# Router columns beside the identity in the products that turn token rows

**Trace summary.** One profiled execution on the slowest core, in us unless ns is written; L12 is line 12 of the kernel. 1 busy time (PEld: TensorE's weight loads), 2 busy tenths in 40 slices (PEclk: granted clock), 3 DMA queues, 4 the chain that ended last, 5 costly groups with the idle time before them and its releaser, 6 DMA issues.

```text
span 917.9 us, 14819 instructions
## 1 busy us (share of the span) xinstructions
PE 758.9 (83%) x5102; PEld 672.8 (73%) x5102; DVE 578.6 (63%) x1106; ACT 435.8 (47%) x866; POOL 343.7 (37%) x381
## 2 busy tenths in 40 slices
PE   6827656899999999999999949858997997984576
PEld 6814436778888888888887849857987996983465
DVE  2328772788888888878786624445676667564332
ACT  2247551655555555564644224324663663561343
POOL 2560321333434343434330556772254236126312
PEclk9868775899999999999999979979999999995555
DMA  9852009600000000000001248853245236213000
GB/s 369 314 176 93 24 0 322 229 0 24 1 24 1 24 1 24 1 24 1 2 30 40 92 139 278 278 167 121 92 128 162 87 110 184 81 65 97 24 23 24
DMA packets 63959, 88.91 MB, mean 97 GB/s; under 512 B 5520, under 2 KB 53392, under 8 KB 63888
## 3 DMA queue, kind: packets, MB, share of 16 engines
q1 hardware_dynamic: 57456, 71.00, 22.8%
q0 software_dynamic: 6144, 16.79, 5.8%
q10 hardware_dynamic: 288, 0.17, 0.1%
HBM read 47.05 MB, written 40.89 MB: 96 GB/s over the span
## 4 chain that ended last, share of the span: by engine, by line
PE 50%; POOL 14%; issue 12%; ACT 9%; DVE 8%; DMA 4%; SPq 2%; ACTq 0%; POOLq 0%; DVEq 0%
PE PS L1315 12%; PE PS L1316 11%; PE PS L1317 11%; POOL sorted_x L696 6%; PE PS L1591 6%; POOL picked L710 4%; DMA stage<-in_wst_dram 2%; POOL w2l L644 1%; PE PS L1386 1%; PE PS L1573 1%; ACT gates L805 1%; PE PS L1514 1%; PE PS L1582 1%; PE PS L1536 1%; ACT hh L824 1%
## 5 line engine op out<-in xcount | busy, mean ns | idle before, releaser
L1315 PE MATMUL PS<-xh,w13h 128*128 128x512 f32 x256 | 104.4, 408 | 8.7 <-DVE xl L1090 8.7
L651 POOL TENSOR_TENSOR cnd<-cnd,gates 128x512 f32<-128x512 f32 x16 | 22.8, 1427 | 215.7 <-ACT cnd L805 215.7
L1316 PE MATMUL PS<-xl,w13h 128*128 128x512 f32 x256 | 103.2, 403 | 0.0
L1317 PE MATMUL PS<-xh,w13l 128*128 128x512 f32 x256 | 102.3, 399 | 0.0
L1591 PE MATMUL PS<-hid,whT 128*128 128x64 f32 x512 | 82.4, 315 | 16.5 <-ACT hid L900 15.8
L1591 PEld LDWEIGHTS PS<-hid,whT 128*128 128x128 f32 x512 | 77.3, 231 | 20.8 <-ACT hid L900 20.7
L696 POOL DMA_INDIRECT sorted_x<-ring,slot_of x64 | 63.0, 984 | 59.9 <-DVE slot_of L1171 30.3
L728 POOL TENSOR_TENSOR o<-z,hid 128x128 f32<-128x128 f32 x64 | 32.1, 501 | 139.2 <-ACT hid L900 139.0
L824 ACT ACTIVATE hh<-hbuf 128x512 fp32r<-128x512 f32 x64 | 40.2, 628 | 85.3 <-DVE hbuf L1099 79.6
L1315 PE MATMUL PS<-x1h,w1h 128*128 128x256 f32 x192 | 59.4, 309 | 18.1 <-ACT gates L805 11.5
L1252 DVE SCALAR_TENSOR_TENSOR uz<-th,z 128x64 f32<-128x64 f32 x128 | 32.9, 257 | 60.9 <-ACT th L892 60.9
(11 more groups left out here) (210 smaller groups left out, 2297.8 us busy)
## 6 DMA issues: line engine op xcount, KB each, us to landing
sorted_x<-zero SPq DMA_DIRECT2D x4, 2944.0 KB, 19.6
rows_in<-sorted_x SPq DMA_DIRECT2D x44, 256.0 KB, 3.3
sorted_y<-by SPq DMA_DIRECT2D x44, 256.0 KB, 2.6
stage<-in_wst_dram SPq DMA_DIRECT2D x16, 512.0 KB, 3.3
Xs<-in_xs_dram SPq DMA_DIRECT2D x8, 512.0 KB, 9.8
Tz<-in_tz_dram SPq DMA_DIRECT2D x8, 512.0 KB, 10.7
xT<-in_xt_dram SPq DMA_DIRECT2D x8, 512.0 KB, 8.6
x_rows<-rowbuf SPq DMA_DIRECT2D x16, 256.0 KB, 2.4
```

The lines of the kernel that those rows point to most:

```text
L1315: pe.matmul(o, wh, bh, start=first, stop=False, **kw)
L1316: pe.matmul(o, wh, bl, start=False, stop=False, **kw)
L1317: return pe.matmul(o, wl, bh, start=False, stop=last, **kw)
```

**Timings so far.**

| what | before |
| --- | --- |
| median of 3 runs | 925.99 us (925.15 to 926.07) |
| the profiled execution, its time and its span | 919.69 us, 917.9 us |
| TensorE busy | 758.9 us, 83% |
| VectorE busy | 578.6 us, 63% |
| ScalarE busy | 435.8 us, 47% |
| stretch 200 to 250 us: TensorE, VectorE, ScalarE busy | 48.41, 41.49, 29.91 us |

**Task.**

```python
x = x + L0(x, cond)                        # convolution, scan
x = x + L1(x, cond)                        # gates, two cumulative sums
# L2:
for e in range(N_SHARED):
    h = silu(x_flat @ s_w1[e].T) * (x_flat @ s_w3[e].T)
    shared_out = shared_out + h @ s_w2[e].T
s = sigmoid(concatenate([x_flat, t_flat]) @ W_router.T)
_, topk_idx = top_k(s + router_bias, 2)
gates = s_sel / (sum(s_sel) + 1e-9)
for e in range(N_EXPERTS):
    routed_out = routed_out + (gelu(x_flat @ r_w1[e].T) @ r_w2[e].T) * gates_full[:, e:e + 1]
x = x + (shared_out / 2 + routed_out) / 4
x = x + L3(cond, x)                        # a recurrence over the 64 steps
```

**Patch.** The separate router products are taken out. The identity that turns the rows gets the router's 16 columns (8 of the rounded weights, 8 of the rest) beside it, so that each product that turns rows is 144 columns wide and gives partial logits as well. The two halves of the rows are turned in the second and the third chunk (the last tile: first and second), and copied, logits with them, in the third and the fourth (the last tile: first and second). The logits are added in the fourth chunk (last tile: second), their Sigmoid is taken in the sixth (last tile: third), and the ranks follow. Both halves now use the two banks O together, the first half copied before the second is written.

```diff
+RW = P + 2 * NE
-        ROUTER_AT = 1
+        def rows_chunk(T, r):
+            return r if T == NT - 1 else (1, 2)[r]
+        def kept_chunk(T, r):
+            return r if T == NT - 1 else (2, 3)[r]
+        def logits_chunk(T):
+            return 1 if T == NT - 1 else 3
+        def router_chunk(T):
+            return 2 if T == NT - 1 else 5
...
-                    if T < NT - 1 and c == ROUTER_AT + 2:
+                    if T < NT - 1 and c == SHC - 1:
                         router_math(pool, T, 2)
...
-                act.activation(rowbuf[:, r, :, :].rearrange("p s d -> p (s d)"), PS[:, O[r], :], ACT.Copy)\
+                act.activation(rowbuf[:, r, :, :], PS[:, O[0]:O[1] + 1, 0:2 * P + 2 * NE], ACT.Copy)\
                    .then_inc(rows_kept, 1)
...
-                if c == ROUTER_AT:
+                if c == router_chunk(T):
                     wait(act, logits_ready, T + 1)
                     act.activation(rt[:, 1, :], rt[:, 0, :], ACT.Sigmoid).then_inc(scores_ready, 1)
...
-                if c == 1:
-                    for r in range(2):
+                for r in range(2):
+                    if c == kept_chunk(T, r):
                         keep_rows(T, r)
...
-                wait(dve, router_product, T + 1)
+                wait(dve, rows_kept, 2 * T + 2)
...
-                if c == 0:
+                if c == logits_chunk(T):
                     router_logits(T)
-                if T == NT - 1 and c == ROUTER_AT:
+                if T == NT - 1 and c == router_chunk(T):
                     for third in range(3):
                         router_math(dve, T, third)
-                if T < NT - 1 and ROUTER_AT < c <= ROUTER_AT + 2:
-                    router_math(dve, T, c - ROUTER_AT - 1)
+                if T < NT - 1 and router_chunk(T) < c:
+                    router_math(dve, T, c - router_chunk(T) - 1)
...
-            def router_pe(T):
-                wait(pe, logits_ready, T)
...
+            def turn_rows(T, r):
+                if r == 0:
+                    wait(pe, x_after_shared, 2 * T)
+                if r == 1:
+                    pe.wait_ge(rows_kept, 2 * T + 1)
+                for i in range(2):
+                    q = slice((2 * r + i) * P, (2 * r + i + 1) * P)
                     for k in range(DH):
...
+                        o = PS[:, O[i], k * P:k * P + RW]
+                        pe.matmul(o, xh[:, k, q], identwr[:, k, :], start=k == 0, stop=False, skip_group_check=True)
+                        last = pe.matmul(o, xl[:, k, q], identwr[:, k, :], start=False, stop=k == DH - 1,
+                                         skip_group_check=True)
                 last.then_inc(rows_turned, 1)
...
-                if c == 0:
-                    router_pe(T)
-                    for r in range(2):
+                for r in range(2):
+                    if c == rows_chunk(T, r):
                         turn_rows(T, r)
```

More of the change, by code:

```diff
@@ L144, in layered_blocks_kernel @@
             r4 = sb("r4", [P, 4, 4], f32, o)
-            rowbuf = sb("rowbuf", [P, 2, 2, D], f32, o)
+            rowbuf = sb("rowbuf", [P, 2, 2, 2 * P + 2 * NE], f32, o)
         stage_place = sb("stage_place", [P, 8 * D])
@@ L164, in layered_blocks_kernel @@
             zero = sb("zero", [P, D], f32, o)
-            identr = sb("identr", [P, P], f32r, o)
+            identwr = sb("identwr", [P, DH, RW], f32r, o)
             chosen = sb("chosen", [P, NSEG, NGS, NE], f32, o)
@@ L181, in layered_blocks_kernel @@
         sc = sb("sc", [P, 12])
-        wr2 = sb("wr2", [P, DH, 2, NE], f32r)
         te = sb("te", [P, NT, NE])
@@ L273, in layered_blocks_kernel @@
         x_rest = sem("x_rest")
-        router_product = sem("router_product")
         logit_part = sem("logit_part")
@@ L548, in _ @@
                     dst = x_rows.rearrange("(s t) p d -> t p s d", t=NT)[T, :, 2 * r:2 * r + 2, :]
-                    sp.dma_start(dst, rowbuf[:, r, :, :]).then_inc(rows_saved[r], 16)
+                    for k in range(DH):
+                        sp.dma_start(dst[:, :, k * P:(k + 1) * P], rowbuf[:, r, :, k * RW:k * RW + P])\
+                          .then_inc(rows_saved[r], 16)
                 if T == NT - 2:
@@ L559, in load_row @@
                     for r in range(2):
-                        sp.wait_ge(rows_saved[r], 16 * NT)
+                        sp.wait_ge(rows_saved[r], 16 * DH * NT)
                 sp.dma_start(ring[:, q, :], x_rows[g]).then_inc(row_loaded[q], 16)
@@ L827, in keep_rows @@
                 wait(act, rows_turned, 2 * T + r + 1)
-                wait(act, rows_saved[r], 16 * T)
-                act.activation(rowbuf[:, r, :, :].rearrange("p s d -> p (s d)"), PS[:, O[r], :], ACT.Copy)\
+                wait(act, rows_saved[r], 16 * DH * T)
+                act.activation(rowbuf[:, r, :, :], PS[:, O[0]:O[1] + 1, 0:2 * P + 2 * NE], ACT.Copy)\
                    .then_inc(rows_kept, 1)
@@ L952, in _ @@
             dve.tensor_copy(cl[:, 0, :], PS[0:B, 4, 0:NE]).then_inc(cl_ready, 1)
-            dve.tensor_copy(wr2[:, :, 0, :], wr[:, 0:2, :]).then_inc(router_split, 1)
             dve.wait_ge(cl_ready, 1)
@@ L956, in _ @@
                               op=ALU.subtract).then_inc(cl_ready, 1)
-            dve.wait_ge(router_split, 1)
-            dve.tensor_tensor(out=wr2[:, :, 1, :], in0=wr[:, 0:2, :], in1=wr2[:, :, 0, :].bitcast(f32),
-                              op=ALU.subtract).then_inc(router_split, 1)
             dve.tensor_scalar(sc[:, 6:8], cols[:, 17:19], -1.0, 1.0, ALU.mult, ALU.add)
@@ L1071, in router_logits @@
                 lg = rt[:, 0, :].rearrange("p (g e) -> p g e", g=4)
-                wait(dve, router_product, T + 1)
+                wait(dve, rows_kept, 2 * T + 2)
                 wait(dve, router_step, K_RD * T)
-                xr = PS[:, G, 0:8 * NE].rearrange("p (g s e) -> p g s e", g=4, s=2)
+                xr = rowbuf[:, :, :, P:P + 2 * NE].rearrange("p r i n -> p (r i) n").rearrange("p g (s e) -> p g s e", s=2)
                 dve.tensor_tensor(out=lg, in0=xr[:, :, 0, :], in1=te[:, T, :].unsqueeze(1).broadcast_to([P, 4, NE]),
@@ L1268, in _ @@
             l0_x(NT - 1)
-            dve.tensor_copy(identr[:, :], ident).then_inc(router_split, 1)
+            for k in range(DH):
+                w = identwr[:, k, (1 - k) * P:(1 - k) * P + 2 * NE]
+                dve.tensor_copy(identwr[:, k, k * 2 * NE:k * 2 * NE + P], ident)
+                dve.tensor_copy(w[:, 0:NE], wr[:, k, :]).then_inc(router_split, 1)
+                dve.wait_ge(router_split, 2 * k + 1)
+                dve.tensor_tensor(out=w[:, NE:2 * NE], in0=wr[:, k, :], in1=w[:, 0:NE].bitcast(f32),
+                                  op=ALU.subtract).then_inc(router_split, 1)
             for c in l0_slots(NT):
@@ L1413, in front_pe @@
                     last.then_inc(gate_products, 1)
-            def router_pe(T):
-                wait(pe, logits_ready, T)
-                for s in range(NSEG):
-                    q = slice(s * P, (s + 1) * P)
-                    o = 2 * NE * s
-                    for k in range(DH):
[L1422 to L1435, removed]
+            def turn_rows(T, r):
[5 more added lines that the diff above has]
+                    q = slice((2 * r + i) * P, (2 * r + i + 1) * P)
+                    for k in range(DH):
+                        o = PS[:, O[i], k * P:k * P + RW]
+                        pe.matmul(o, xh[:, k, q], identwr[:, k, :], start=k == 0, stop=False, skip_group_check=True)
+                        last = pe.matmul(o, xl[:, k, q], identwr[:, k, :], start=False, stop=k == DH - 1,
+                                         skip_group_check=True)
                 last.then_inc(rows_turned, 1)
@@ L1612, in _ @@
                 front_pe(c % 6, c // 6)
-            pe.wait_ge(router_split, 3)
+            pe.wait_ge(router_split, 2 * DH)
             pe.wait_ge(s_wh, 16)
```

**Predicted.** The prediction took TensorE to bound the shared stage. It summed +11.4 us for tiles two to seven, a 1.2 us gain in the first and +0.7 us in the last to +11 us: 937 us, range 927 to 945.

**After the run.** New time over old: 1.0124, so slower.

| what | before | after |
| --- | --- | --- |
| median | 925.64 us (925.15 to 926.07, 4 runs) | 936.93 us (934.33 to 940.16, 4 runs) |
| ratio to before | | 1.0124 (95% interval 1.0085 to 1.0163) |
| profiled execution: time, span | 919.69 us, 917.9 us | 934.33 us, 932.6 us |
| TensorE busy | 758.9 us | 747.6 us |

The kernel became slower by 1.2%, although TensorE is busy 11.3 us less.

A forecast was written before the change was run, and what follows sets the result against it.

The forecast's parts named there:

- TensorE bounds the stage, and taking sixteen products out of a tile saves 1.71 us: Shared stage: TensorE is the bound; a tile's sixteen router products cost 1.71 us, at most 13.7 us over eight tiles.
- The wait is 3.6 us: Before the second layer, TensorE, ready at 321.63, stands about 3.6 us until ScalarE's second row copy ends near 325.2.
- ScalarE, freed of the router's Sigmoid and its table loads in the second chunk, could reach the copy about 3 us sooner: Rival: ScalarE reaches the second copy about 3 us sooner, most of 13.7 us stays, 917 us; chance of faster 0.11.
- In tiles two to seven the wait less the saving is 6 x 1.9 = 11.4 us: Tiles two to seven, gates' Sigmoid in the third chunk: 6 x (3.6 - 1.7) = +11.4 us.
- The first tile gains 1.2 us: First tile of the shared stage: the change was claimed to gain some 1.2 us there.
- The later ranks cost a little, in the last tile: Last tile: the sort gets its ranks a chunk later, taken to eat the tile's own saving, +0.7 us.

**Why the prediction was right.**

The forecast was 937 us, 11 us slower; measured were 936.93 us, a ratio of 1.0124 (1.0085 to 1.0163). The main cause is the one that it named: the second copy of the turned rows stands on ScalarE behind the fourth chunk's Silu, the second layer writes the same PSUM banks, and TensorE waits for the copy, 3.59 us in each of tiles two to seven and 2.07 us in the first, 23.6 us in all. With that copy alone moved ahead of the gates' Sigmoid the changed kernel took 904.57 us, against 924.41 us for the kernel before; with that copy alone made late, the kernel before took 949.39 us. The mechanism is shown; that the total came out within 0.1 us is in part luck, as the terms show.

- **TensorE bounds the stage, and taking sixteen products out of a tile saves 1.71 us.** Right in kind, too large in size. With the copy early a tile took 45.29 us against 46.51 us before at full clock, a saving of 1.22 us. The difference of 0.49 us is about what a new wait costs: the second half of the rows is turned into the same banks and waits for the first copy, so its first product starts 0.75 us behind the one before it (316.34 to 317.09), where 0.23 us is the pace. Sixteen columns more cost nothing: the products still start 0.11 to 0.12 us apart. The Trainium skill, "TensorE: Matmul & The Clock Gate", section "LDWEIGHTS (loading the stationary operand)", gives the time of a load in ns as its columns divided by 1.2; for 128 columns that is an estimate of 107 ns. At full clock the trace agrees: products of 8, 16, 128 and 144 columns all start 0.11 us apart. At the lower clock it does not: around 152 us in the kernel before, at a granted clock of 0.50, identity products start 0.21 to 0.22 us apart. That a narrow product costs its weight load is read from these distances; no run tried it by itself.
- **The wait is 3.6 us.** Right: TensorE stood for 3.59 us; in the length of a tile at full clock that cost 3.87 us (49.16 - 45.29). It was worked out from the kernel before alone, as the end of a fixed row of ScalarE's work (gate evacuation, table load, Sigmoid, rounding, table load, Silu, copy), less TensorE's own work in that time. The Trainium skill, "ScalarE: Activation LUTs", section "What ACT_TABLE_LOAD costs", gives 1283 ns for a load and about 2.66 us with a drain. The load agrees (1.28 us); the whole does not, since the Sigmoid started 1.29 us after the start of its table load.
- **ScalarE, freed of the router's Sigmoid and its table loads in the second chunk, could reach the copy about 3 us sooner.** This was the way to a faster kernel, and it did not happen: ScalarE stood idle 2.68 us ahead of the gates, waiting for TensorE's gate products, so freeing it could not bring anything forward.
- **In tiles two to seven the wait less the saving is 6 x 1.9 = 11.4 us.** This step is mis-sized: in the traces these six tiles became 19.2 us longer, from 2.6 to 5.1 us a tile. In the third tile, at full clock before and after, it was 2.65 us: 3.87 us for the wait less 1.22 us saved. The rest is the clock, which was left out. Behind five of the six waits TensorE ran at the lower clock for some 3 to 5 us: the fourth to sixth tile took 50.7 us and the second 51.59 us, against 49.16 us in the third, which had the same wait and no fall. The kernel before had falls too, in three tiles (48.1 us against 46.51), among or right behind its narrow products and without any wait.
- **The first tile gains 1.2 us.** Too little: its end came 4.3 us sooner. The granted clock between 144 and 200 us was 0.93 instead of 0.81; no run shows why.
- **The later ranks cost a little, in the last tile.** Right in kind, the size too small: 0.7 us were forecast, with no row behind them; in the trace of the changed kernel the last tile is 1.5 us longer up to the end of the sort. With the late ranks alone the kernel before took 927.95 us, 0.48% more (0.24 to 0.71), with a wait of 4.4 us for the last rank step ahead of the sort.

The total came out closer than its parts: forecast were 11.4 - 1.2 + 0.7 = 10.9 us, the traces have 19.2 - 4.3 + 1.5 = 16.4 us to the end of the sort, and 14.7 us in their spans. The medians differ by 11.3 us, mainly because the traced execution of the kernel before was some 6 us faster than its median. Why the clock falls in some tiles and not in others was not tried and stays open.

**What to carry to other kernels.**

When work is moved to free a busy engine, look for the buffer whose release moves with it: here a 0.6 us copy, placed behind a function that needs a table load, held up the engine that the change had relieved. The wait can be read before the change is built: take the work that stands ahead of the copy from its common starting point, and take away what the waiting engine can do meanwhile. Put the copy into idle time that the copying engine already has, as ahead of the gates here; then the same change is a gain of 2.3% (904.57 us against 924.41).

**What the runs showed of the hardware that was not expected.**

A wait can cost more than its length. In the fourth tile of the changed kernel, after 3.5 us without a product, TensorE's granted clock was 0.54 for the next 3.6 us, so mostly at the lower level of 1.2 GHz, and its 512-column products started 0.43 us apart, not 0.23. That tile took 50.70 us; the third, in which the clock stayed at 1.00 behind the same wait, took 49.16 us.

The clock also fell without a wait. The following row, of the kernel before in its view by stretches, lies behind sixteen router and sixteen identity products that followed each other without a gap; TensorE is busy throughout, and the clock is 0.50. In the fifth and sixth tile the fall begins among the identity products; in the second, third and seventh, with the same products, the clock stayed at 1.00.

```profile
308.90:312.10 3.20, 3.20 (x10) 2.52 (x10) 3.05 (x5) 1.43 (x3) 1.28 (x2) 0.50 0.00 0
```

In the changed kernel with the copy early, which has neither the router products nor the long wait, the clock stayed at 1.00 from 200 to 400 us. That is part of why it gained more than the products' own time: 45.29 us a tile against 48.1 us in the tiles of before that had a fall. Each of the two alone went with falls, the router products in the kernel before and the wait in the changed kernel; that they cause them is not shown.
